# Two f16 parts of the values with a scale per head, in place of three bf16 parts

**Profiler page.** One profiled execution on the slowest core, in us unless ns is written; L12 is line 12 of the kernel. 1 busy time (PEld: TensorE's weight loads), 2 busy tenths in 40 slices (PEclk: granted clock), 3 DMA queues, 4 the chain that ended last, 5 costly groups with the idle time before them and its releaser, 6 DMA issues. The chain is left out here.

```text
span 3222.6 us, 57074 instructions
## 1 busy us (share of the span) xinstructions
PE 3108.3 (96%) x18944; PEld 2572.2 (80%) x18944; DVE 2003.3 (62%) x3785; ACT 1094.8 (34%) x1697; POOL 1418.3 (44%) x702
## 2 busy tenths in 40 slices
PE   7999999998999999998799999999997999999997
PEld 5888888888899889987577777777776888888886
DVE  4555555553344434434577777777755888888887
ACT  4322222222222222221477777777770000000000
POOL 4555656552322322232477777777771222222221
PEclk9999999998999999999799999999998999999998
DMA  7766666667333433333666666666684112111120
GB/s 272 271 242 234 223 239 226 233 231 291 129 116 126 137 117 117 125 116 104 172 167 167 167 167 168 167 170 167 170 267 180 66 64 72 60 72 65 63 73 34
DMA packets 271110, 503.12 MB, mean 156 GB/s; under 512 B 85072, under 2 KB 151248, under 8 KB 270800
## 3 DMA queue, kind: packets, MB, share of 16 engines
q1 hardware_dynamic: 194848, 434.77, 43.5%
q10 hardware_dynamic: 71600, 50.87, 4.8%
q0 software_dynamic: 4608, 16.78, 1.3%
HBM read 325.53 MB, written 176.55 MB: 156 GB/s over the span
## 5 line engine op out<-in xcount | busy, mean ns | idle before, releaser
L996 POOL TENSOR_TENSOR at_w_lo<-at_w_full,at_w_hi 128x1152 f16<-128x1152 f32 x256 | 611.3, 2388 | 262.4 <-ACT at_w_hi L981 261.0
L977 ACT ACTIVATE at_w_full<-at_ps_s 128x512 f32<-128x512 f32 (+3 forms) x768 | 365.2, 486 | 234.3 <-PE at_ps_s L1060 155.9
L1082 PE MATMUL at_ps_o<-at_v_parts,at_w_hi 128*128 128x195 bf16 x2304 | 408.9, 248 | 0.0
L1080 PE MATMUL at_ps_o<-at_v_parts,at_w_lo 128*128 128x130 bf16 x2304 | 390.7, 222 | 1.4 <-POOL at_w_lo L996 1.4
L1030 PE MATMUL at_ps_m<-at_k_twice,at_q_split 128*128 128x512 f32 (+2 forms) x768 | 331.7, 434 | 27.8 <-DMA at_k_twice<-k_hi_d 14.3
L1128 DVE CUSTOM_DVE_ANT_0 at_masked<-at_ps_m,at_mask_q 128x384 bf16<-128x384 f32 (+3 forms) x512 | 267.4, 523 | 126.6 <-PE at_ps_m L1030 89.8
L1471 DVE SCALAR_TENSOR_TENSOR ff_vx<-ff_h_x,ff_w 128x1024 bf16<-128x1024 f32 x256 | 315.3, 1232 | 4.5
L981 ACT ACTIVATE at_w_hi<-at_w_full 128x1152 f16<-128x1152 f32 x256 | 298.1, 1165 | 8.1
L70 PE MATMUL pr_ps_q<-pr_xt_hi,fr_w_hi 128*128 128x256 f32 x960 | 272.4, 284 | 3.8 <-DMA fr_w_lo<-w_lo_d 3.8
L71 PE MATMUL pr_ps_q<-pr_xt_lo,fr_w_hi 128*128 128x256 f32 x960 | 269.9, 281 | 0.0
L93 POOL TENSOR_TENSOR ff_mv<-ff_mv,ff_minus_half 128x1 f32<-128x1 f32 x64 | 94.5, 1477 | 396.7 <-DVE ff_mv L84 396.7
(11 more groups left out here) (165 smaller groups left out, 7657.4 us busy)
## 6 DMA issues: line engine op xcount, KB each, us to landing
fr_xt_raw<-in_x_t SPq DMA_DIRECT2D x64, 512.0 KB, 5.2
at_k_twice<-k_hi_d SPq DMA_DIRECT2D x128, 256.0 KB, 5.4
v_parts_d<-kv_cv_parts SPq DMA_DIRECT2D x32, 780.0 KB, 5.6
at_v_parts<-v_parts_d SPq DMA_DIRECT2D x64, 390.0 KB, 3.2
w_hi_d<-kv_ck_hi SPq DMA_DIRECT2D x32, 512.0 KB, 3.5
w_lo_d<-kv_ck_lo SPq DMA_DIRECT2D x32, 512.0 KB, 3.1
kv_w_raw<-in_ctx_t SPq DMA_DIRECT2D x32, 512.0 KB, 6.3
kv_w_raw<-in_ctx_v SPq DMA_DIRECT2D x32, 512.0 KB, 6.8
```

What stands on the lines that cost most here:

```text
L977: act.activation(w_full[:, p, at + start:at + last], ps_s[slot % 2][:, start - first:last - first], ACT.Exp, scale=DH ** -0.5).then_inc(w_ ...
L996: pool.tensor_tensor(w_lo[:, p, :], w_full[:, p, :], w_hi[:, p, :], ALU.subtract).then_inc(w_lo_ready, 1)
L1080: pe.matmul(o_tile(i, VLESS), w_lo[:, p, at:at + P], v_parts[:, u, j, 0:VLESS], start=opens, stop=False, skip_group_check=True)
L1082: mm = pe.matmul(o_tile(i, VCOLS), w_hi[:, p, at:at + P], v_parts[:, u, j, :], start=False, stop=j == min(i, TPB // 2), skip_group_check=True)
```

**Timings so far.**

- time, median of 3 runs: 3223.0 us (3222.22 to 3225.03)
- the profiled execution's own time: 3224.72 us
- its span in the profile: 3222.6 us
- TensorE matmul busy (PE): 3108.3 us, 96%
- TensorE weight load busy (PEld): 2572.2 us, 80%
- VectorE busy (DVE): 2003.3 us, 62%
- ScalarE busy (ACT): 1094.8 us, 34%
- GpSimd busy (POOL): 1418.3 us, 44%
- mean granted TensorE clock: 0.982 of full

**Reference program.**

```python
x = _layernorm(x + _L0_attn_ref(x, W_in, b_in, W_out, b_out))
x = _layernorm(x + _L0_xattn_ref(x, ctx_2048, ctx_2048))
x = _layernorm(x + _L0_ffn_ref(x, U, V, W1, b1, W2, b2))

# _L0_xattn_ref: 16 heads of 64, per batch and head
scores = jnp.einsum('bhqd,bhkd->bhqk', q, kj) * SCALE
scores = jnp.where(causal[None, None], -jnp.inf, scores)
...
out = out * (s / new_s) * exp_old + jnp.einsum('bhqk,bhkd->bhqd', exp_c / new_s, vj)
```

**Patch.** The values get two f16 parts of 65 columns (64 and the ones or zeros column) instead of three bf16 parts. Both are scaled per head, by 2^14 over the head's largest absolute value, and the inverse is applied when a head's output is normalised. For the maximum, VectorE reduces each channel of the context tile, puts the results on the diagonal of a 128 x 128 matrix, TensorE multiplies that with a matrix of ones so that every partition has all 128 maxima, and VectorE reduces them per head. ScalarE now makes the high part with the scale, VectorE the low part; GpSimd makes neither. Extracts of the diff:

```diff
-PARTS = 3
+PARTS = 2
 VG = DH + 1
 VCOLS = PARTS * VG
-VLESS = 2 * VG
+TOP_LOG2 = 14
+TOP_FLOOR = 1e-28
...
-            cv_parts = c.sb("kv_cv_parts", [P, 2 * TPB, VCOLS], BF16)
+            cv_parts = c.sb("kv_cv_parts", [P, 2 * TPB, VCOLS], F16)
...
+            ps_tops = c.ps("kv_ps_tops", [P, P])
...
-                    sp.wait_ge(cv_low_ready, t + 1)
+                    sp.wait_ge(cv_low_ready, t * 2 + 1)
                     sp.dma_start(cv_raw.rearrange("p (e n) -> p e n", e=2),
...
                 def values(t):
                     act.wait_ge(cv_loaded, 16 * t + 16)
                     act.wait_ge(cv_stored, 16 * t + 16)
-                    act.activation(cv_parts[:, :, 0:DH], cv_raw.rearrange("p (t d) -> p t d", d=DH),
-                                   ACT.Copy).then_inc(cv_top_ready, 1)
-                    act.wait_ge(cv_rest_ready, t + 1)
-                    act.activation(cv_parts[:, :, VG:VG + DH], cv_raw.rearrange("p (t d) -> p t d", d=DH),
-                                   ACT.Copy).then_inc(cv_mid_ready, 1)
+                    act.wait_ge(scale_ready, t + 1)
+                    for e in range(2):
+                        act.activation(cv_parts[:, e * TPB:(e + 1) * TPB, 0:DH],
+                                       cv_raw[:, e * BANK:(e + 1) * BANK].rearrange("p (t d) -> p t d", d=DH),
+                                       ACT.Copy, scale=head_scale[:, e:e + 1]).then_inc(cv_hi_ready, 1)
 
                 def context(t):
                     rows(t * 2 + 1)
+                    rows(t * 2 + 2)
                     values(t)
-                    rows(t * 2 + 2)
...
-                def rows(m):
+                def rows(m, t=None):
                     pool.wait_ge(ck_hi_ready, m + 1)
                     pool.wait_ge(ck_lo_stored, 16 * m + 16)
+                    if t is not None:
+                        pool.wait_ge(channel_ready, t + 1)
                     pool.tensor_tensor(ck_lo[:, :], ck_raw, ck_hi[:, :], ALU.subtract).then_inc(ck_lo_ready, 1)
 
-                def values(t):
-                    rest = cv_raw.rearrange("p (t d) -> p t d", d=DH)
-                    pool.wait_ge(cv_top_ready, t + 1)
-                    pool.tensor_tensor(rest, rest, cv_parts[:, :, 0:DH], ALU.subtract).then_inc(cv_rest_ready, 1)
-                    pool.wait_ge(cv_rest_ready, t + 1)
-                    pool.wait_ge(cv_mid_ready, t + 1)
-                    pool.tensor_tensor(cv_parts[:, :, 2 * VG:2 * VG + DH], rest, cv_parts[:, :, VG:VG + DH],
-                                       ALU.subtract).then_inc(cv_low_ready, 1)
...
+                def spread_tops(t):
+                    pe.wait_ge(tops_ready, t + 1)
+                    pe.matmul(ps_tops[:, :], all_ones[:, :], tops[:, :], start=True, stop=True).then_inc(spread_ready, 1)
+
                 def keys_and_values(t, u, first=False, last=False):
...
                         mm.then_inc(ready, 1)
+                        if side == (1 if first else 0):
+                            spread_tops(t)
...
+                def channel_tops(t):
+                    dve.wait_ge(ck_loaded, 16 * (t * 2 + 1) + 16)
+                    dve.tensor_reduce(channel_top[:, :], ck_raw, AX_X, ALU.max,
+                                      apply_absolute_value=True).then_inc(channel_ready, 1)
+                    dve.wait_ge(channel_ready, t + 1)
+                    dve.wait_ge(spread_ready, t)
+                    dve.tensor_scalar(tops[:, :], ident[:, :], channel_top[:, 0:1], None, ALU.mult).then_inc(tops_ready, 1)
+
+                def scales(t):
+
+                    dve.wait_ge(unit_ready, t * 2)
+                    dve.wait_ge(spread_ready, t + 1)
+                    dve.tensor_reduce(head_tops[:, :], ps_tops[:, :].rearrange("p (e d) -> p e d", e=2), AX_X,
+                                      ALU.max).then_inc(head_ready, 1)
+                    dve.wait_ge(head_ready, t + 1)
+                    dve.tensor_scalar(head_tops[:, :], head_tops[:, :], TOP_FLOOR, 2.0 ** -TOP_LOG2,
+                                      ALU.max, ALU.mult).then_inc(unit_ready, 1)
+                    dve.wait_ge(unit_ready, t * 2 + 1)
+                    dve.wait_ge(cv_low_ready, t * 2 + 1)
+                    dve.reciprocal(head_scale[:, :], head_tops[:, :]).then_inc(scale_ready, 1)
+                    dve.tensor_copy(unit_all[:, bass.ds(t * 2, 2)], head_tops[:, :]).then_inc(unit_ready, 1)
+
+                def values_lo(t):
+                    for e in range(2):
+                        at = slice(e * TPB, (e + 1) * TPB)
+                        dve.wait_ge(cv_hi_ready, t * 2 + e + 1)
+                        dve.scalar_tensor_tensor(out=cv_parts[:, at, VG:VG + DH],
+                                                 in0=cv_raw[:, e * BANK:(e + 1) * BANK].rearrange("p (t d) -> p t d", d=DH),
+                                                 scalar=head_scale[:, e:e + 1], in1=cv_parts[:, at, 0:DH],
+                                                 op0=ALU.mult, op1=ALU.subtract).then_inc(cv_low_ready, 1)
+
                 def tile(t, pair, u, batch=None):
...
+                    channel_tops(t)
                     dve.wait_ge(acc_ready, t)
                     dve.wait_ge(k_ready, t + 1)
                     dve.tensor_tensor(k_rows[:, :], ps_k[:, :], bias[:, 0:D], ALU.add).then_inc(k_read, 1)
+                    scales(t)
...
                     dve.tensor_tensor(odd, rot[:, 2, :], rot[:, 3, :], ALU.add).then_inc(roped, 1)
+                    values_lo(t)
                     dve.wait_ge(v_ready, t + 2)
...
-                        pe.matmul(o_tile(i, VLESS), w_lo[:, p, at:at + P], v_parts[:, u, j, 0:VLESS],
+                        pe.matmul(o_tile(i, VG), w_lo[:, p, at:at + P], v_parts[:, u, j, 0:VG],
                                   start=opens, stop=False, skip_group_check=True)
                         mm = pe.matmul(o_tile(i, VCOLS), w_hi[:, p, at:at + P], v_parts[:, u, j, :],
...
-                    dve.tensor_tensor(o_sum[:, u, :, :], o_raw[:, :, 0:DH], inverse.to_broadcast([P, TPB, DH]),
-                                      ALU.mult).then_inc(o_final, 1)
+                    dve.scalar_tensor_tensor(out=o_sum[:, u, :, :], in0=o_raw[:, :, 0:DH],
+                                             scalar=unit_all[:, bass.ds(n, 1)],
+                                             in1=inverse.to_broadcast([P, TPB, DH]), op0=ALU.mult, op1=ALU.mult
+                                             ).then_inc(o_final, 1)
```

More of the change, by code:

```diff
@@ L93, in rsqrt, with stage_front @@
     return pool.tensor_tensor(mv[:, 3:4], mv[:, 2:3], minus_half[:, :], ALU.pow)
-def stage_front(nc, sems, a_all, ident, x, x_t, w_in_t, b_in, rope_rows, ctx_t, ctx_v, w_out_t, b_q, b_out, rope_cols,
+def stage_front(nc, sems, a_all, unit_all, ident, x, x_t, w_in_t, b_in, rope_rows, ctx_t, ctx_v, w_out_t, b_q, b_out, rope_cols,
                 w1, v_t, u_t, k_hi_d, k_lo_d, w_hi_d, w_lo_d, v_parts_d, x1, x1_hi_t, x1_lo_t):
@@ L115, in stage_front @@
         ones = shared.sb("kv_ones", [P, 1])
+        channel_top, tops = shared.sb("kv_channel_top", [P, 1]), shared.sb("kv_tops", [P, P])
+        all_ones = shared.sb("kv_all_ones", [P, P])
+        head_tops, head_scale = shared.sb("kv_head_tops", [P, 2]), shared.sb("kv_head_scale", [P, 2])
         with ExitStack() as early:
@@ L170, in stage_front @@
         ck_hi_ready, ck_lo_ready = c.sem("kv_ck_hi_ready"), c.sem("kv_ck_lo_ready")
-        cv_top_ready, cv_rest_ready = c.sem("kv_cv_top_ready"), c.sem("kv_cv_rest_ready")
-        cv_mid_ready, cv_low_ready = c.sem("kv_cv_mid_ready"), c.sem("kv_cv_low_ready")
+        cv_hi_ready, cv_low_ready = c.sem("kv_cv_hi_ready"), c.sem("kv_cv_low_ready")
+        channel_ready, tops_ready, spread_ready = (c.sem(f"kv_{n}_ready") for n in ("channel", "tops", "spread"))
+        head_ready, unit_ready, scale_ready = (c.sem(f"kv_{n}_ready") for n in ("head", "unit", "scale"))
         ck_hi_stored, ck_lo_stored = c.sem("kv_ck_hi_stored"), c.sem("kv_ck_lo_stored")
@@ L240, in store_values @@
                 def store_values(t):
-                    sp.wait_ge(cv_low_ready, t + 2)
+                    sp.wait_ge(cv_low_ready, t * 2 + 3)
                     sp.dma_start(v_parts_d[bass.ds(t * 2 * P, 2 * P), :].rearrange("(e p) n -> p e n", p=P),
@@ L422, in _ @@
                 act.wait_ge(ck_lo_ready, ROWS + 1)
-                act.wait_ge(cv_low_ready, TILES + 1)
+                act.wait_ge(cv_low_ready, TILES * 2 + 1)
                 split_block(0, block_hi)
@@ L466, in _ @@
                 pool.memset(cv_parts[:, :, DH:VG], 1.0).then_inc(cleared, 1)
-                pool.wait_ge(ones_ready, 2)
+                pool.wait_ge(ones_ready, 3)
                 def split(t, u):
@@ L477, in root @@
                     pool.tensor_tensor(rinv[:, :], n2[:, :], minus_half[:, :], ALU.pow).then_inc(rinv_ready, 1)
-                def rows(m):
+                def rows(m, t=None):
```

(30 more changed lines are left out.)

**Outcome.** The edit cost 2.3% of the run time.

The changed kernel takes 3299.19 us (3297.27 to 3299.7, 4 runs) against 3222.91 us for the kernel before in the same comparison: a ratio of 1.0234, 95% interval 1.0217 to 1.0252. It is 76 us slower, where 50 us less were forecast.

A forecast was written before the change was run, and what follows sets the result against it. The prediction took TensorE to bound the kernel in all stages. Its terms, 65 us gained in the attention less 5, 7 and 3 us of costs, netted 50 us, giving 3172 us, range 3112 to 3196.

The forecast's parts named there:

- the sum: Whole kernel: 65 us gained in the attention, less 5, 7 and 3 us of costs, net 50 us.
- nearly all of the attention's gain reaches the end: Attention: of 65 us gained, nearly all shortens the kernel, as VectorE's sums shrink and other engines have slack; 5 us may return.
- TensorE bounds the attention, and the other engines have slack: Attention: TensorE sets the time, with value products of 4,608 matmuls, a pair per 0.14 us; the other engines have slack.
- the narrow product gains only 0.003 us: Attention: the 65-column value product is held by its successor's weight load, estimated 0.053 us; 7 us gained in all.
- 65 us from the attention, of which 5 return as waits for the maxima: Attention: faster value products, 60 us from wide and 7 us from narrow ones, give 65 us; 5 us may return.
- if f16 loads keep up with 65 columns: Attention: the narrow product gains 0.027 us too, time near 3117 us; no chance of its own given.
- per tile 0.23 us for the product that spreads the maxima, 3 us at the last tile: Keys-and-values stage: fp32 product on TensorE costs 7 us over 32 tiles; the last tile's later value split costs 3 us.
- the strongest way to a slower kernel: Keys-and-values stage: late channel maxima stall TensorE 2.5 us in each of 32 tiles; 3253 us; slower given 0.05.

**Why the prediction was wrong.**

The forecast was 3172 us, and the chip took 3299 us. The main cause is one that the sum had no term for: where VectorE's loops came to lie in its program. The step that failed is that nearly all of the attention's gain reaches the end because the other engines have slack there. The change adds instructions to VectorE ahead of the attention's loop and four inside it, and in that place part of the loop's code is fetched again at each of the 13 returns. The trace shows VectorE idle for about 3.9 and 2.1 us per return with nothing to wait for, two packets of the instruction queue starting within each of the longer gaps, TensorE idle for up to 3.8 us behind it, and TensorE's granted clock at 0.50 for 8.8 us after one such gap. That this costs the time was shown both ways: with 64 idle instructions put ahead of the loop, and nothing else, the attention of the changed kernel fell from 921 to 835 us and the whole from 3299 to 3218 us; with 113 put into the kernel before, that kernel rose from 3228 to 3358 us. The instruction queue carried 108 packets in both slow cases, and 22 in the kernel before. In the middle of the attention, from 1660 to 2300 us, it carried 56 and 51 packets in the slow cases and none in the kernel before or in the changed kernel with its loop moved. With 56 idle instructions, which leave both VectorE's loops without gaps, the changed kernel took 3203 us: of the 127 us between forecast and result the place of the loops makes 96, and terms of the sum that were mis-sized the other 31.

The Trainium skill, in "Runtime: NRT & Kernel Launch", section "Instruction fetch mechanics", states that a taken branch whose target is outside the two pages held, of 256 instructions each, forces a fetch of that page before execution goes on. The trace agrees in kind: a loop of 268 instructions shows gaps of 3.9 and 2.1 us a return, with instruction packets in them, in one place and neither in two others.

Point by point:

- Forecast: TensorE bounds the attention, and the other engines have slack. Right for the kernel before (TensorE busy 853.6 of 873.3 us there). In the changed kernel the slack did not help: VectorE is busy 583.5 of 921.1 us, less than before, and still holds TensorE up. Busy time says nothing of time in which an engine has no instruction to run.
- Forecast: the narrow product gains only 0.003 us, since the load of its successor's weights takes an estimated 0.053 us. This step failed, to the other side: halving the 0.107 us of an fp32 load was no measure of an f16 load. The narrow product starts its successor after 0.03 us, so the load of 128 x 128 f16 weights does not hold it up even behind 65 columns. The pair went from 0.14 to 0.09 us. Summed over the attention with the loops in good places, the distances from one value product to the next within these pairs and between them fell from 269 to 164 us, a gain of 105 us, not 67. The Trainium skill's page "TensorE: Matmul & The Clock Gate", section "LDWEIGHTS (loading the stationary operand)", gives columns / 1.2 ns, which is 107 ns for 128 columns, and the fp32 loads with one moving column agree at 107 ns. For 128 columns of weights that are not fp32, the same page of the Trainium skill, section "Weight-path perf modes — Fast Weight Load (FWL) and DoubleRow", has a faster path, measured there at about twice the speed; an estimate from that page is 53 ns. Here two f16 loads fit into the 0.09 us of a pair, 45 ns each in the mean, and the measurement decides.
- Forecast: 65 us from the attention, of which 5 return as waits for the maxima. With the loops in good places the attention fell by 41.2 us (873.3 to 832.1). The waits were mis-sized: TensorE waits 20.4 us for the normalising, 20.2 for the maxima and 6.5 for the row of negated maxima, against 9.8 us for the maxima before, 37 us more. With the inverse of the sums moved out of the PSUM bank that it shares with the maxima, the first of these waits went and the attention took 817 us. Of the other 27 us that are missing of the 105, some 19 lie between the starts of the maxima's and the scores' matmuls; no run took them apart.
- Forecast as a rival: if f16 loads keep up with 65 columns, the time is near 3117 us. The loads did keep up, and the time did not follow: with both loops free of gaps the changed kernel still took 3203 us, because of those waits and of the keys-and-values stage.
- Forecast: per tile 0.23 us for the product that spreads the maxima, 3 us at the last tile, 10 us together in the keys-and-values stage. It became 16.5 us. The steady tile grew by half of what was reckoned, from 22.40 to 22.52 us, about 4 us in all, and the last tile by 1.2 us. The first two tiles were missed: there the spread waits for the context load and the maximum, and up to the start of the third tile 11.7 us are lost. The lines of VectorE and of TensorE in the changed kernel:

```profile
46.67 1.22 DVE L668 TENSOR_REDUCE kv_channel_top<-kv_w_raw 128x1 f32<-128x1024 f32 x1 [12.15 <-DMA kv_w_raw<-in_ctx_t]
```

```profile
48.27 0.58 PE L556 MATMUL kv_ps_tops<-kv_tops,kv_all_ones 128*128 128x128 f32 x1 [9.83 <-DVE kv_tops L672]
...
68.32 0.79 PE L556 MATMUL kv_ps_tops<-kv_tops,kv_all_ones 128*128 128x128 f32 x2 [5.81 <-DVE kv_tops L672]
```

  TensorE waits 9.8 and 5.8 us there, and behind the second wait its granted clock is 0.50 from 68.32 to 73.50 us. The kernel before had one wait of 8.0 us for GpSimd in that stretch, in place of these.
- Forecast as a rival: the strongest way to a slower kernel is a stall of 2.5 us in each of 32 tiles, from channel maxima that come late. It did not come: after the second tile TensorE shows no wait for the spread. The slower kernel came by another way.

What stays open: the exact rule by which a loop's place is good or bad. The attention's loop was fetched anew when it began 572 instructions into VectorE's program, and not when it began at 628 or 636; that of the kernel before was at 578, and not at 465. With 64 idle instructions the experts' loop showed four gaps of 4.1 us, and with 56 it showed none; the attention's loop was free of gaps in both. Open also is what the projections' 5.7 us are.

**What to carry to other kernels.**

A change that adds instructions to an engine moves every loop behind them, and a loop that ran without fetches may then be fetched again at each return. So look for idle time that ends in "issue" at the same instruction of every round and for the packets of the instruction queue; if both rise, put idle instructions ahead of the loop before judging the change (here 86 us of attention against 41 us of real gain). And when one engine is made faster, add up the hand-overs it will run into, not only the busy time of the others.

**What the runs showed of the hardware.**

- In each of 13 returns of a loop on VectorE two 8 KB packets of the instruction queue start within 3.9 us of idle time. Moved by 56 or 64 instructions, the same loop shows neither the packets nor the gaps.
- A gap of about 4 us on VectorE cost TensorE more than its length: after 3.57 us of idle time it ran at a granted clock of 0.50 for 8.8 us, and two heads of four took 15.8 and 16.9 us instead of 12.64.
- Products with 128 x 128 f16 weights and 65 and 130 moving columns start 0.03 and 0.06 us after one another, each with a weight load of its own, while fp32 loads with one moving column paced at 0.107 us.
- Eight idle instructions, 64 instead of 56, made the experts' loop 13.6 us longer (762.1 against 748.5 us), with four gaps of up to 4.1 us in it.
